# The last quarter of the channel mix in two halves, read from the banks of the turned scores

**Profiler page.** How to read it: one execution, slowest core, us unless ns; L and a number is a source line. 1 busy time by engine, 2 the same in 40 slices (tenths; PEclk the granted TensorE clock), 3 DMA queues, 4 the chain that set the end, 5 groups by cost and what they waited for, 6 DMA issues and landing times. The chain is left out here.

```text
span 1216.3 us, 33705 instructions
## 1 busy us (share of the span) xinstructions
PE 1086.9 (89%) x13131; PEld 630.1 (52%) x13131; DVE 931.6 (77%) x1453; ACT 696.1 (57%) x1324; POOL 364.0 (30%) x240
## 2 busy tenths in 40 slices
PE   3899999999999999999999983776899999999985
PEld 1345554554555555555455563774665545555443
DVE  6888888988888898988889876236877676776767
ACT  3567666666666757666676655343235555555552
POOL 0542552463355255336425513651000000000000
PEclk8899999999999999999999995898669999998997
DMA  6856665556556655655566544111733021110001
GB/s 184 229 130 146 151 139 144 139 129 155 138 142 138 145 143 132 162 141 128 136 149 152 135 132 142 41 41 48 225 122 123 19 60 37 54 54 19 2 2 35
DMA packets 65866, 138.14 MB, mean 114 GB/s; under 512 B 13217, under 2 KB 33602, under 8 KB 61714
## 3 DMA queue, kind: packets, MB, share of 16 engines
q1 hardware_dynamic: 63954, 132.87, 43.3%
q0 software_dynamic: 1856, 4.52, 1.3%
HBM read 62.77 MB, written 22.41 MB: 70 GB/s over the span
## 5 line engine op out<-in xcount | busy, mean ns | idle before, releaser
L482 ACT ACTIVATE a_probs<-a_score,a_negmax 128x1024 f32<-128x1024 f32 x256 | 285.4, 1115 | 247.8 <-DVE a_negmax L567 247.8
L567 DVE TENSOR_REDUCE a_negmax<-a_score 128x1 f32<-128x1024 f32 x256 | 309.7, 1210 | 92.3 <-PE a_score L362 91.9
L1759 DVE TENSOR_REDUCE a_lowest<-a_score 128x1 f32<-128x512 f32 (+3 forms) x320 | 181.9, 631 | 73.3 <-PE a_score L1563 38.2
L1705 ACT ACTIVATE a_probs_T<-a_score_T 128x1024 f32<-128x1024 f32 (+1 forms) x192 | 146.8, 810 | 133.6 <-PE a_score_T L1537 92.1
L328 POOL TENSOR_TENSOR residual<-residual,a_scaled 128x512 f32<-128x512 f32 x62 | 79.1, 1277 | 335.5 <-ACT a_scaled L494 335.5
L573 DVE STREAM_TRANSPOSE a_probs_Tb<-a_probs 128x1024 f32<-128x1024 f32 x128 | 157.1, 1228 | 0.1
L573 DVE STREAM_TRANSPOSE a_probs_Ta<-a_probs 128x1024 f32<-128x1024 f32 x128 | 156.9, 1226 | 0.0
L362 PE MATMUL a_score<-a_k_halvesa,a_q_twicea 64*128 64x512 f32 x512 | 141.9, 642 | 12.6 <-DMA a_k_halvesa<-a_k_turned 10.6
L362 PE MATMUL a_score<-a_k_halvesb,a_q_twiceb 64*128 64x512 f32 x512 | 140.5, 635 | 1.2 <-ACT a_probs L482 1.1
L374 PE MATMUL a_acc<-a_probs_Ta,a_v_repa 32*64 32x256 f32 x4096 | 132.7, 386 | 4.7 <-ACT a_scaled L494 3.9
L374 PE MATMUL a_acc<-a_probs_Tb,a_v_repb 32*64 32x256 f32 x4096 | 126.1, 380 | 1.8 <-ACT a_scaled L494 1.8
(11 more groups left out here) (261 smaller groups left out, 1445.9 us busy)
## 6 DMA issues: line engine op xcount, KB each, us to landing
shared<-shared SPq DMA_DIRECT2D x136, 128.0 KB, 2.3
a_v_repa<-rows_v SPq DMA_DIRECT2D x64, 256.0 KB, 4.4
a_v_repb<-rows_v SPq DMA_DIRECT2D x64, 256.0 KB, 4.7
a_xn_cur<-normed_T SPq DMA_DIRECT2D x17, 512.0 KB, 3.3
rows_v<-a_v_stage SPq DMA_DIRECT2D x68, 128.0 KB, 2.4
a_q_twicea<-a_q_turned SPq DMA_DIRECT2D x32, 256.0 KB, 3.6
a_q_twiceb<-a_q_turned SPq DMA_DIRECT2D x32, 256.0 KB, 3.3
a_k_halvesa<-a_k_turned SPq DMA_DIRECT2D x32, 128.0 KB, 3.6
```

What stands on the lines that cost most here:

```text
L482: nc.scalar.activation(probs[s % 2][:], score_ps[s % 2][:], ACT.Exp, bias=negmax[:, s:s + 1], accum_out=den[:, s:s + 1]).then_inc(probs_re ...
L567: nc.vector.tensor_reduce(negmax[:, s:s + 1], score_ps[s % 2][:], axis=AX.X, op=ALU.max, negate=True)\
L1705: nc.scalar.activation(probs_T[k % 4][:, 2 * hp:2 * hp + 2, 0:hi - lo], score_T_ps[n % 2][:, :, 0:hi - lo], ACT.Exp).then_inc(pair_free, 1)
L1759: nc.vector.tensor_reduce(to, src, axis=AX.X, op=ALU.max, negate=True).then_inc(bank_free, 1)
```

**Timings so far.**

| What | us |
|---|---|
| median of three runs | 1210.44 |
| the profiled execution's own time | 1218.09 |
| its span | 1216.3 |
| TensorE busy | 1086.9 (89%) |
| VectorE busy | 931.6 (77%) |
| ScalarE busy | 696.1 (57%) |
| chain of waits: last projection added | 1197.20 to 1197.90 |
| chain of waits: last add to the residual ends | 1213.55 |

**Task.**

```python
x_prev = jnp.concatenate([jnp.zeros((B, 1, C), x.dtype), x[:, :-1, :]], axis=1)
xr = mu_r * x + (1.0 - mu_r) * x_prev
xk = mu_k * x + (1.0 - mu_k) * x_prev
r = jax.nn.sigmoid(jnp.einsum('btc,dc->btd', xr, W_r))
k = jnp.einsum('btc,dc->btd', xk, W_k)
k_act = jnp.square(jax.nn.relu(k))
out = r * jnp.einsum('btc,dc->btd', k_act, W_v)
# x = x + channel_mix(layernorm(x))
```

**Change tried.** The fourth quarter leaves the lists of the other quarters and gets functions of its own. Its 512 tokens are handled as two halves of 256, in the banks that held the turned scores (`score_T_ps`) and the output of the attention (`out_ps`), which are idle by then. ScalarE does the two scalings by `mu` and the relu straight from the banks and the sigmoid straight from the receptance bank; the copy of the receptance is gone. TensorE does six fixed 256-column products before the turning. Gating and adding of quarter 2 and the adding of quarter 1 come behind the two squares of the last quarter in VectorE's order. The last store is split in two of 128 KB.

```diff
+                for h in range(2):
+                    sp.wait_ge(x_done, QUARTERS + h)
+                    sp.dma_start(rows[:, T - 4 + 2 * h:T - 2 + 2 * h, :], core.x[:, T - 4 + 2 * h:T - 2 + 2 * h, :]).then_inc(stored, 16)
...
+                def last_quarter():
+                    pe.wait_ge(pair_free, len(pair))
+                    for _ in range(6):
+                        keep_busy(score_T_ps[1][:, 0, 0:256])
+                    for h in range(2):
+                        pe.wait_ge(xn_ready, QUARTERS + h)
+                        for t in range(2):
+                            ins = nc.tensor.transpose(score_T_ps[0][:, h, t * P:t * P + P], xn[1][:, 2 * h + t, :], core.ident[:])
+                        ins.then_inc(last_filled, 1)
+                    for h in range(2):
+                        pe.wait_ge(last_ready, MIXED[h][0])
+                        nc.tensor.matmul(score_T_ps[1][:, h, 0:256], mix_w[:, 1, :], half_of(xk, h), start=True, stop=True).then_inc(last_filled, 1)
+                    pe.wait_ge(last_ready, MIXED[1][1])
+                    pe.wait_ge(out_copied, 2 * GROUPS)
+                    for t in range(4):
+                        ins = nc.tensor.matmul(out_ps[:, t * P:t * P + P], xr[:, t * P:t * P + P], mix_w[:, 0, :], start=True, stop=True)
+                    ins.then_inc(last_filled, 1)
+                    for h in range(2):
+                        pe.wait_ge(last_ready, SQUARED[h])
+                        for t in range(2):
+                            ins = nc.tensor.matmul(score_T_ps[0][:, h, t * P:t * P + P], half_of(k_sq, h)[:, t * P:t * P + P], mix_w[:, 2, :], start=True, stop=True)
+                        ins.then_inc(last_filled, 1)
...
+                def last_quarter():
+                    act.wait_ge(r_mixed, QUARTERS - 1)
+                    act.wait_ge(xT_kept, XT_KEPT[2])
+                    for h in range(2):
+                        turned_x = score_T_ps[0][:, h, 0:256]
+                        act.wait_ge(last_filled, TURNED[h])
+                        nc.scalar.activation(xT[1][:, 1 + 256 * h:257 + 256 * h], turned_x, ACT.Copy).then_inc(last_kept, 1)
+                        if h == 0:
+                            act.wait_ge(bank_filled, bank["r", QUARTERS - 2] + 1)
+                        nc.scalar.activation(half_of(xk, h), turned_x, ACT.Copy, scale=mu[:, 1:2]).then_inc(last_kept, 1)
+                        nc.scalar.activation(half_of(xr, h), turned_x, ACT.Copy, scale=mu[:, 0:1]).then_inc(last_kept, 1)
+                    for h in range(2):
+                        act.wait_ge(last_filled, KEYED[h])
+                        if h == 0:
+                            act.wait_ge(sq_done, QUARTERS - 1)
+                        nc.scalar.activation(half_of(k_relu, h), score_T_ps[1][:, h, 0:256], ACT.Relu).then_inc(last_kept, 1)
+                    act.wait_ge(last_filled, REC)
+                    nc.scalar.activation(last_gates, out_ps[:], ACT.Sigmoid).then_inc(last_kept, 1)
...
+                def mix_last():
+                    for h in range(2):
+                        last = xT[1][:, 256 * h:256 * h + 256]
+                        dve.wait_ge(last_kept, XT_AT[h])
+                        for i, to in enumerate((xk, xr)):
+                            dve.wait_ge(last_kept, SCALED[h][i])
+                            nc.vector.scalar_tensor_tensor(out=half_of(to, h), in0=last, scalar=rest[:, 1 - i:2 - i], in1=half_of(to, h), op0=ALU.mult, op1=ALU.add).then_inc(last_ready, 1)
+
+                def square_last():
...
+                        nc.vector.tensor_tensor(half_of(k_sq, h), half_of(k_relu, h), half_of(k_relu, h), ALU.mult).then_inc(last_ready, 1)
+
+                def add_last():
+                    dve.wait_ge(last_kept, GATE)
+                    for h in range(2):
+                        dve.wait_ge(last_filled, VALUED[h])
+                        nc.vector.tensor_tensor(half_of(last_gates, h), score_T_ps[0][:, h, 0:256], half_of(last_gates, h), ALU.mult).then_inc(last_ready, 1)
+                        dve.wait_ge(last_ready, PROD[h])
+                        rows = core.x[:, T - 4 + 2 * h:T - 2 + 2 * h, :]
+                        nc.vector.tensor_tensor(rows, rows, half_of(last_gates, h).rearrange("p (t d) -> p t d", t=2), ALU.add).then_inc(x_done, 1)
...
+                    if j == LAST:
+                        mix_last()
+                        square_last()
                     for q in due(ADDED, j):
                         added(q)
+                    if j == LAST + 1:
+                        add_last()
```

More of the change, by code:

```diff
@@ L1332, in block_attention @@
         QUARTERS = B * N // 512
-        WEIGHTS_AT, FRONT, TURN_X = 168, (167, 168, 187, 203), (171, 175, 190, 204)
-        KEYS, RECEPTANCE, VALUES = (174, 178, 194, 205), (174, 178, 197, 205), (177, 181, 203, 206)
-        GATES, GATED, ADDED = (195, 195, 200, 205), (199, 204, 204, 206), (199, 205, 205, 206)
+        WEIGHTS_AT, FRONT, TURN_X = 168, (167, 168, 187, 203), (171, 175, 190)
+        KEYS, RECEPTANCE, VALUES = (174, 178, 194), (174, 178, 197), (177, 181, 203)
+        GATES, GATED, ADDED, LAST = (195, 195, 200), (199, 204, 205), (199, 205, 205), 204
+        last_filled, last_kept, last_ready = (sem(f"f_last_{n}") for n in ("filled", "kept", "ready"))
+        TURNED, KEYED, REC, VALUED = (1, 2), (3, 4), 5, (6, 7)
+        XT_AT, SCALED, RELU, GATE = (1, 4), ((2, 3), (5, 6)), (7, 8), 9
+        MIXED, SQUARED, PROD = ((1, 2), (3, 4)), (5, 6), (7, 8)
         mix_rows, mix_w, mu, rest = sb("mix_rows", [P, 3, D]), sb("mix_w", [P, 3, D]), sb("mu", [P, 2]), sb("rest", [P, 2])
@@ L1343, in block_attention @@
         v_kept = [parts[1][1][:, 512 * i:512 * i + 512].bitcast(F32) for i in (2, 3)]
-        *gate, k_relu = (parts[0][0][:, 512 * i:512 * i + 512].bitcast(F32) for i in range(3))
+        *gate, k_relu, last_gates = (parts[0][0][:, 512 * i:512 * i + 512].bitcast(F32) for i in range(4))
+        half_of = lambda tile, h: tile[:, 256 * h:256 * h + 256]
         mix_loaded, rest_ready, front_step, xn_ready, xT_kept, xT_cleared = (sem(f"f_{n}") for n in ("mix_loaded", "rest_ready", "front_step", "xn_ready", "xT_kept", "xT_cleared"))
@@ L1350, in due @@
         def due(at, j):
-            return [q for q in range(QUARTERS) if at[q] == j]
+            return [q for q in range(len(at)) if at[q] == j]
         def live(j):
@@ L1485, in _ @@
                 rows = out.rearrange("b (t p) d -> p (b t) d", p=P)
-                for q in range(QUARTERS):
+                for q in range(QUARTERS - 1):
                     sp.wait_ge(x_done, q + 1)
                     sp.dma_start(rows[:, 4 * q:4 * q + 4, :], core.x[:, 4 * q:4 * q + 4, :]).then_inc(stored, 16)
-                sp.wait_ge(stored, 16 * QUARTERS)
+                for h in range(2):
+                    sp.wait_ge(x_done, QUARTERS + h)
+                    sp.dma_start(rows[:, T - 4 + 2 * h:T - 2 + 2 * h, :], core.x[:, T - 4 + 2 * h:T - 2 + 2 * h, :]).then_inc(stored, 16)
+                sp.wait_ge(stored, 16 * (QUARTERS + 1))
             @block.gpsimd
@@ L1686, in _ @@
                         value(q)
+                    if j == LAST:
+                        last_quarter()
             @block.scalar
@@ L1719, in keep_normed @@
                         nc.scalar.activation(xT[1][:, 0:1], score_ps[n % 3][:, 511:512], ACT.Copy).then_inc(xT_kept, 1)
-                    if q == 3:
-                        act.wait_ge(r_mixed, q - 1)
                     nc.scalar.activation(xT[q % 2][:, 1:513], score_ps[n % 3][:], ACT.Copy).then_inc(xT_kept, 1)
@@ L1850, in front @@
                         ins = nc.vector.tensor_scalar(xn[q % 2][:, t % 4, :], core.x[:, t, :], moments[:, t, 0:1], rstd[:, t:t + 1], ALU.subtract, ALU.mult)
-                    ins.then_inc(xn_ready, 1)
+                        if t % 4 == 3 or (q == QUARTERS - 1 and t % 4 == 1):
+                            ins.then_inc(xn_ready, 1)
                 def mix(q):
@@ L1882, in keep_receptance @@
                     dve.wait_ge(bank_filled, n + 1)
-                    if q == 3:
-                        dve.wait_ge(gate_done, 1)
                     nc.vector.tensor_copy(r_kept[q % 3], score_ps[n % 3][:]).then_inc(bank_free, 1)
@@ L1908, in added @@
                     nc.vector.tensor_tensor(rows, rows, gate[q % 2].rearrange("p (t d) -> p t d", t=4), ALU.add).then_inc(x_done, 1)
+                def mix_last():
[6 more added lines that the diff above has]
+                def square_last():
+                    dve.wait_ge(bank_filled, bank["v", QUARTERS - 2] + 1)
+                    for h in range(2):
+                        dve.wait_ge(last_kept, RELU[h])
+                        nc.vector.tensor_tensor(half_of(k_sq, h), half_of(k_relu, h), half_of(k_relu, h), ALU.mult).then_inc(last_ready, 1)
+                def add_last():
+                    dve.wait_ge(last_kept, GATE)
+                    for h in range(2):
```

(2 more changed lines are left out.)

**Estimate beforehand.** The prediction took the tail, one serial chain of some 11 us, as what the change touches. Shortening it by halves was to take likeliest 2.9 us off the 1210.44 us of three runs, giving 1207.5 us, range 1204.0 to 1210.8.

**Outcome.** Run time stayed within half a per cent, down by 0.41%.

The changed kernel takes 1202.67 us, the median of 21 runs (1199.61 to 1207.82). The kernel before, measured as often beside it, takes 1207.81 us (1203.02 to 1213.90, but for one execution of 1995.10 us; without that one the median is 1207.43 us, and the ratio leaves it out). The ratio is 0.9959 with a 95% interval of 0.9943 to 0.9974, so about 5 us or 0.4% are gone, at least 3.1 us by the interval. The three runs that stood ahead of the prediction had a median of 1210.44 us; eighteen more brought it down by 2.6 us.

What follows compares the result with a forecast made beforehand.

Steps and rivals of the forecast that it cites:

- the sum: In the tail behind the last normalization: all the steps together most likely take 2.9 us off the time.
- a chain of about 11 us: The tail from the last normalization (1201.63) to the last add (ending 1213.55), taken as one serial chain, some 11 us.
- The six ScalarE passes in a row: Copy and two scalings per half, 0.39 us each, end near 1205.2 and pace the mixing, ready about 1205.7 against 1206.87.
- a few tenths: At the program's end: the smaller last store should save a few tenths of a us, but queues behind three others.
- full clock to the end: In the tail, if the six fixed products keep the clock up: last add ends near 1210.5, 3.0 us earlier.
- half clock to the end: In the tail at half clock: values end near 1210.3 and the last add near 1211.2, 2.3 us earlier.
- The old work on VectorE: After the last square: 2.0 us of gating quarter 2 and two adds, so the last gating starts only near 1208.8.
- The table loads: In the tail: clock stays low, relu and sigmoid each load about 1.3 us, end near 1211.5; no separate chance given.

**Why the prediction of the sum held and the time fell out of the range.**

The prediction was a chain of about 11 us behind the last normalization (11.92 us by its own two figures), shortened by halves; its sum was 2.9 us less, and its time 1207.5 us with a range down to 1204.0. Measured were 1202.67 us.

**The main cause.** The gain is the shorter serial chain of the last quarter. From the start of the last quarter's statistics to the end of the last add it took 15.62 us before and takes 12.79 us after; with the smaller last store the program ends 3.14 us sooner behind the same point. The largest part is the two halves: with the quarter kept whole and all else of the change but the split store in place, that stretch took 14.37 us, so 1.58 of the 2.83 us went with them. In the halved form the last key product ends 8.53 us into the stretch, where the whole product ended at 10.41 us before and at 9.82 us in the whole-quarter form. Behind that product a further 0.95 us is gone: the sigmoid used to stand behind a copy of the receptance (0.69 us) and an old add (0.61 us), and now follows the receptance at once, beside the values.

**The sum.** The forecast of 2.9 us stands against a measured 3.14 us. The six ScalarE passes in a row were forecast as pace setters of the mixing. They were, from 1193.49 us until the last key scaling of the second half at 1195.24 us, and the second key product followed at 1195.88 us. Sharing the scalings so is still better than the old way: given back to VectorE, they made the stretch 0.49 us longer. The last store, put at "a few tenths", brought 0.31 us. That the two sums agree so well is in part luck, as the steps on the clock and on the old work below show.

**The clock.** Two whole cases were reckoned, full clock to the end or half clock to the end, and both missed. The clock stayed at 2.4 GHz through the turning, fell to 1.2 GHz for the second key product and nearly all of the receptance (granted clock 0.54 from 1195.0 to 1198.0 us, receptance 1.91 us), and was up again for the values (1.09 us). The last add ended 2.83 us sooner, between the 2.3 us of the slow case and the 3.0 us of the fast one. TensorE had been idle for 1.60 us and then busy for 0.99 of 2.10 us before the fall. The Trainium skill's page "TensorE: Matmul & The Clock Gate", in "What's actually happening", describes a gate with two levels set by how busy the engine has lately been; the two levels and the fall after sparse work are what these rows show.

**The six fixed products.** The prediction set the full-clock case 0.7 us ahead of the other and gave these products the credit. Removed alone, they cost 0.15 us. Added alone to the kernel before, they brought 0.47 us, which is the turning of four tiles falling from 1.12 to 0.66 us. In the changed kernel ScalarE's passes pace the chain behind the turning, the old adds on VectorE set when the first gating starts, and the slower value product of the second half lies under the gating and adding of the first, so their effect is mostly covered.

**The old work on VectorE.** It was forecast that gating quarter 2 and two adds for the quarters before would hold up the last gating, which would start 10.87 us into the stretch. They did, and it started at 11.13. The first half's values ended at 1199.25 us and the sigmoid at 1199.44 us, but VectorE was in the adds until 1199.77 us and began the gating at 1199.70. This hid most of what the clock cost: the receptance ended 10.23 us into the stretch, where the full-clock case had 8.97, yet the last add ended at 12.79, where that case had 12.57. With the scalings given back to VectorE all values ended at 1198.69 us and the gating began at 1198.93, as the adds let go. In the whole-quarter form the same adds cost about half a microsecond: values done at 1203.25 us, gating from 1203.76 us. No run moved these adds, so what the chain would take without them is not shown.

**The table loads.** The rival by which relu and sigmoid each need a load of 1.3 us did not occur. In the tail of the trace after, neither has a load ahead of it; the last one, 1.28 us, stands at 1182.47 us ahead of the first quarter's sigmoid. The Trainium skill's page "ScalarE: Activation LUTs", in "Table sets: the hidden batching unit", states that cheap functions such as relu and copy are in every set; here copy, relu and sigmoid followed each other in one loaded set, and the trace agrees.

**The time and the range.** This is the step that failed: the starting point of the sum, and a lower bound set as if it were known. The forecast took 1210.44 us, the median of three runs, as the starting point. With 21 runs the same kernel has 1207.81 us, and 2.63 of the 4.83 us between forecast and measurement are that. The other 2.20 us lie between the 2.94 us forecast and the 5.14 us between the medians, of which the traces account for 3.14. The remainder of 2.0 us (1.6 if the one execution of 1995.10 us is left out of the kernel before) was not found anywhere in the changed program. Ahead of the last quarter one and the same kernel reached that quarter at 1197.93 us in one execution and at 1183.86 us in another, and the changed kernel, timed anew on one chip beside the kernel before, had a ratio of 0.9972, against 0.9959 at first; three of its variants, unaltered ahead of the tail, came out at 0.9981, 0.9991 and 0.9994. In the median these four were 4.47, 4.07, 2.38 and 0.95 us quicker than the kernel before, 2.97 us in the mean, and their shorter stretches and last stores account for 3.17, 2.70, 3.05 and 1.26 us, 2.55 us in the mean; so these later runs leave 0.4 us, and not 2, for a gain ahead of the tail. That the remainder is the spread of executions is the reading that fits all of this; the intervals, about 0.3 to 0.4% wide on each side in these later runs, are too wide to prove it, so its cause stays open. The lower bound of 1204.0 us left room for the spread of single runs around a base that was itself uncertain by more than the whole effect.

**What to carry to other kernels.**

Where a serial chain crosses three engines, two halves pay even though each pass has its fixed cost: 256 columns took ScalarE 0.39 us against 0.60 us for 512, and still 1.58 of the 2.83 us came from the halves. When a step's input comes early, look at what else its engine has in its order ahead of it: here old work with no hurry held the last gating up by a quarter of a microsecond, and once by half. For a change of a few microseconds in a program whose start-to-tail time moves by 14 us, measure the stretch itself from a fixed instruction in several traces; in two traces of each kernel it repeated within 0.02 us, where the ratios of whole times from 10 or 12 runs still had intervals of 3.4 to 5.1 us on each side. Before forecasting an absolute time, ask how well the starting point is known: here it was off by nearly as much as the change brought.

**What the runs showed of the hardware that was not expected.**

- The clock gained ahead of a sparse stretch is lost inside it. With the six products alone, and with them in the changed kernel with its quarter whole, the turning of four tiles took 0.66 us, but the key product of 512 columns behind it took 2.08 and 2.07 us, as long as without them, against 1.12 us for quarter 2. The engine had waited 2.34 and 2.21 us ahead of it.
- ScalarE did the relu of 512 columns from a bank in 0.60 us, where VectorE took 0.69 us before the change; in float32 from PSUM, handing this pass to ScalarE cost nothing.
- The scaling by a column of `mu` with the same 256 columns took ScalarE 0.47 to 0.50 us against 0.39 us for the plain copy, so a scale read from a tile added about 0.1 us to the pass.
